# An attention and feed-forward block on eight cores: the first stage rebuilt, with modulation on VectorE, keys and values ahead of queries, and products grown block by block

## The chip, the cores and the metric

One Trainium2 chip (trn2), eight cores, one program on all of them. The time is device microseconds of the slowest core for one execution of the whole program; lower is better.

## The reference, cut to what matters

```python
mod = (silu(c) @ wmod).reshape(2, 6, 1, 1024)            # c: 2 x 1024, wmod: 1024 x 6144
sa, ca, ga, sb, cb, gb = (mod[:, i] for i in range(6))
ga = (2 * (ga >= 0) - 1) * maximum(abs(ga), 0.25)        # the same for gb
h = layernorm(x) * (1 + ca) + sa                         # x: 2 x 2048 x 1024, float32
Q, K, V = rope(h @ Wq), rope(h @ Wk), h @ Wv             # 32 query heads, 8 key and value heads, 32 wide
x = x + ga * (softmax(causal(Q @ K.T / sqrt(32))) @ V) @ Wo
h = layernorm(x) * (1 + cb) + sb
x = x + gb * (h @ W.T + b + routed_lora(h))              # one of four ranks by a softmax gate
```

Everything is float32. The kernel keeps that accuracy by splitting each operand of the large products into a high part (rounded to fp32r) and a low part (the rest), and by adding three products: high by high, high by low, low by high.

## The kernel before, in words

Each core takes one of the two batch elements and 512 of its 2048 query rows (every fourth row, so that the causal work is even). It computes the queries of its own 512 rows, and the keys and values of all 2048 rows. The program has three stages.

**First stage: normalise, modulate, project.** It works on five chunks of 512 rows: the core's own rows first (chunk 0, for queries), then the four chunks of the sequence (1 to 4, for keys and values). A chunk of x (2 MB) is loaded by SyncE (`load_x`, L481), VectorE takes mean and variance (`sums_of`, `variance`, L939 to L952), GpSimd the inverse root (L654), VectorE normalises in place (`norm`, L957). TensorE transposes each of the eight 128-column blocks of it into PSUM (`turn`, L1282), ScalarE applies scale and shift twice, once as full float32 (`hf`, L761) and once as the high part (`hT`, L762), and the low part is a subtraction, for even blocks on VectorE (L962), for odd ones on GpSimd (L658). Then TensorE multiplies a whole unit at a time: a query or key unit is 128 output columns over all eight blocks, 24 matmuls 512 wide (`rot_part`, L1303), a value unit is 128 rows over all eight blocks, 24 matmuls 256 wide (`v_part`, L1320). There are 8 query units, 2 key units and 4 value units for each of four chunks. VectorE rotates queries and keys (`rotate`, L978 to L986), ScalarE makes the high part (L776), GpSimd the low part (L668), SyncE stores both to scratch in memory (`store`, L500). The query weights are split in the same way, high on ScalarE (L770), low on GpSimd or VectorE (L664, L968), in four buffers.

**The modulation** `silu(c) @ wmod` is computed on TensorE in 24 pieces of 256 columns. A piece is 1 MB of wmod that goes through one of three 8 KB-per-partition staging buffers (`stage`), which it shares with the query, key and value weights (`load_piece`, L479). For a piece, `mod_rows` (L1263) issues 16 matmuls with silu(c) stationary, VectorE copies the row out (L929), `mod_turn` (L1272) turns it into columns with 4 matmuls, and VectorE stores those (L936). Eight pieces come ahead of the first modulated rows, the other sixteen are spread over the chunks. The order on TensorE is written out by hand, so a piece that hasn't landed holds everything behind it.

**Second stage: attention**, eight groups of four heads, one key head each. The softmax shift is the exact row maximum: a ring of 4 PSUM banks takes score tiles (`max_round`, L1337) whose maxima VectorE reduces (L1053), 40 rounds for each group; the maxima of a group are turned and sent by DMA into two extra rows of its query tile (`shift_rows`, L529). The scores themselves (L1363) wait for these rows. 49 uses of the ring lie ahead of the first score (`EARLY`): they are interleaved with the last chunk's value products. Queries of a group are read from scratch by 12 DMAs (3 copies by 4 heads, `load_q`, L511) in runs of 128 bytes, keys by 3 (`load_k`, L516). SyncE's queue is in order too: in the end of the first stage it holds the loads of groups 1 and 2, then `shift_rows(0)`.

**Third stage: output product, second norm, feed-forward** (L1411, L1554 and around them). The change leaves it as it is, but for reading `mod` in a layout without the second batch column.

## Time and profile before

| What | Value |
|---|---|
| Times of three runs | 730.24, 732.63, 745.33 us |
| Median | 732.63 us |
| Span of the profiled execution, slowest core (core 3) | 731.3 us (the other cores 706.1 to 727.9) |
| TensorE busy in that span | 661.8 us (90%) |
| VectorE, ScalarE, GpSimd busy | 409.6, 285.4, 265.3 us |
| Moved by DMA | 80.72 MB, 110 GB/s in the mean |

The span goes from the first to the last instruction of core 3; the profiled execution's own time is this span with a little around it, and the median of the timed runs is 1.3 us above it. All durations below are of this one execution and this one core. The granted clock is the share of TensorE's full speed that the throttle passed in a stretch. DMA share is the mean busy share of the core's 16 DMA engines.

### The profile page before, as it was taken

The numbers are of one execution on the slowest core, as the hardware profiler recorded it, in microseconds if no ns is written. First come the engines' busy times: TensorE is split into PE (matmuls) and PEld (weight loads), VectorE is DVE, ScalarE is ACT, GpSimd is POOL, SyncE is SP. The second block draws the span as 40 slices with busy tenths as digits, with TensorE's granted clock in tenths as the row PEclk, the third lists the DMA queues.
The fourth block names the chain that finished last, engine by engine and source line by source line (L and its number), as shares of the span: only waits on it lengthen the run. The fifth ranks groups of instructions, "written<-read, shape, count | busy, mean of one in ns | idle before, by whom it ended". The sixth has DMA issues, their size and how long they took to land.

```text
span 731.3 us, 11023 instructions; the slowest of 8 cores (706.1 to 731.3 us)
## 1 busy us (share of the span) xinstructions
PE 661.8 (90%) x4380; PEld 428.5 (59%) x4380; DVE 409.6 (56%) x753; ACT 285.4 (39%) x528; POOL 265.3 (36%) x157
## 2 busy tenths in 40 slices
PE   0698699869899899899999999999999899979997
PEld 0466477748688677445454545444454455757875
DVE  3326943726345378455757676767676370756442
ACT  1134144151513300354546555555555534343220
POOL 1015725121222140243564646464645545151000
PEclk9999899988878687688899999999999989998999
DMA  8969557749667437101204040404000430850001
GB/s 226 278 215 303 198 191 216 251 116 271 172 187 207 89 96 144 17 1 31 58 6 84 3 87 2 87 2 88 1 3 1 109 139 6 253 159 1 30 31 56
DMA packets 102182, 80.72 MB, mean 110 GB/s; under 512 B 58257, under 2 KB 89361, under 8 KB 101458
## 3 DMA queue, kind: packets, MB, share of 16 engines
q1 hardware_dynamic: 102130, 80.01, 39.8%
q8 instruction: 35, 0.57, 0.4%
q14 instruction: 17, 0.14, 0.1%
HBM read 69.37 MB, written 10.49 MB: 109 GB/s over the span
## 4 chain that ended last, share of the span: by engine, by line
PE 67%; DMA 16%; POOL 4%; DVE 4%; SPq 4%; issue 2%; ACT 2%; DVEq 0%; POOLq 0%
PE ps L1363 14%; PE ps L1377 11%; PE ps L1337 9%; DMA stage<-in_wmod 9%; PE ps L1303 8%; PE ps L1554 8%; PE ps L1388 5%; PE ps L1320 3%; DMA stage_g<-in_wT 3%; PE ps L1263 3%; PE ps L1411 2%; SPq L511 2%; PE ps L1282 2%; DMA stage<-in_wq 2%; POOL w L737 2%
## 5 line engine op out<-in xcount | busy, mean ns | idle before, releaser
L1053 DVE TENSOR_REDUCE maxp<-ps 128x1 f32<-128x512 f32 (+2 forms) x320 | 182.2, 605 | 91.8 <-PE ps L1337 59.2
L861 ACT ACTIVATE probs<-ps 128x512 f32<-128x512 f32 (+1 forms) x320 | 163.9, 535 | 153.8 <-PE ps L1363 75.1
L723 POOL TENSOR_TENSOR probs<-probs,probs 128x1920 f32<-128x1920 f32 (+3 forms) x64 | 151.8, 2377 | 159.0 <-ACT probs L861 148.6
L1363 PE MATMUL ps<-qst,kst 98*128 98x512 f32 (+1 forms) x320 | 141.0, 448 | 3.7 <-DMA qst<-shift_row 2.1
L1337 PE MATMUL ps<-kst,qst 96*128 96x512 f32 (+2 forms) x320 | 130.9, 427 | 1.6 <-DVE maxp L1053 1.3
L1363 PEld LDWEIGHTS ps<-qst,kst 98*128 98x128 f32 x320 | 63.3, 199 | 82.0 <-ACT probs L861 51.8
L1377 PE MATMUL ps<-probs,v 128*32 128x512 f32 (+15 forms) x1024 | 88.5, 419 | 0.0
L1337 PEld LDWEIGHTS ps<-kst,qst 96*128 96x128 f32 x320 | 66.3, 209 | 7.6 <-DVE maxp L1053 5.6
L1263 PE MATMUL ps<-stage,silu 128*32 128x256 f32 x384 | 32.9, 471 | 36.4 <-DMA stage<-in_wmod 36.4
L658 POOL TENSOR_TENSOR hT<-hf,hT 128x512 fp32r<-128x512 f32 x20 | 25.6, 1279 | 87.0 <-ACT hT L762 87.0
L1320 PE MATMUL ps<-wv,hT 128*128 128x256 f32 x384 | 57.1, 308 | 0.0
L1320 PEld LDWEIGHTS ps<-wv,hT 128*128 128x128 f32 x384 | 54.9, 219 | 0.7
L1303 PE MATMUL ps<-hT,wq 128*128 128x512 f32 x192 | 51.6, 426 | 2.0 <-DVE hT L962 1.0
L668 POOL TENSOR_TENSOR qhl<-q,qhl 128x512 fp32r<-128x512 f32 x16 | 21.2, 1322 | 85.6 <-ACT qhl L776 85.6
L776 ACT ACTIVATE qhl<-q 128x512 fp32r<-128x512 f32 x16 | 10.1, 631 | 107.3 <-DVE q L986 107.3
L1411 PE MATMUL ps<-wo,ot 128*128 128x512 f32 x192 | 48.7, 410 | 2.3 <-DVE wo L1104 2.3
L1303 PE MATMUL ps<-hT,wk 128*128 128x512 f32 x192 | 50.1, 424 | 0.6 <-POOL hT L658 0.6
L1554 PE MATMUL ps<-w,hT_g 128*128 128x512 f32 x192 | 48.7, 410 | 0.5 <-DVE hT_g L1193 0.5
L761 ACT ACTIVATE hf<-ps,mod 128x512 f32<-128x512 f32 x40 | 31.5, 788 | 43.5 <-DVE mod L936 29.3
L1303 PEld LDWEIGHTS ps<-hT,wq 128*128 128x128 f32 x192 | 38.8, 207 | 11.0 <-POOL hT L658 1.4
L1303 PEld LDWEIGHTS ps<-hT,wk 128*128 128x128 f32 x192 | 39.7, 210 | 8.9 <-POOL hT L658 1.0
L1388 PE MATMUL ps<-probs,ones 128*32 128x64 f32 (+7 forms) x512 | 44.5, 421 | 0.0
(119 smaller groups left out, 740.4 us busy)
## 6 DMA issues: line engine op xcount, KB each, us to landing
stage<-in_wmod SPq DMA_DIRECT2D x24, 1024.0 KB, 12.1
x<-in_x SPq DMA_DIRECT2D x8, 1024.0 KB, 8.7
qst<-q_scratch SPq DMA_DIRECT2D x96, 64.0 KB, 3.0
kst<-k_scratch SPq DMA_DIRECT2D x21, 256.0 KB, 5.1
stage<-in_wq SPq DMA_DIRECT2D x4, 1024.0 KB, 13.3
q_scratch<-qhl SPq DMA_DIRECT2D x8, 512.0 KB, 3.5
k_scratch<-qhl SPq DMA_DIRECT2D x8, 512.0 KB, 5.2
stage_g<-in_wo SPq DMA_DIRECT2D x8, 512.0 KB, 3.9
```

Of the source, the lines that this page charges most:

```text
L723: nc.gpsimd.tensor_tensor(both, both, probs[second % PB][:, 2 * j + 1:NT, :, :], ALU.add).then_inc(pair_added, 1)
L861: nc.scalar.activation(probs[tile % PB][:, u0:u1, :, :].rearrange("p u h r -> p (u h r)"), s_exp[:, n % 2, 0:(u1 - u0) * P], ACT.Exp, scal ...
L1053: nc.vector.tensor_reduce(maxp[:, g % 2, u, t0 // ROUND_TILES:t0 // ROUND_TILES + 1], s_max[:, r % RING_BUFS, 0:(t1 - t0) * P], AX.X, ALU. ...
L1263: ins = nc.tensor.matmul(mod_ps[c:c + D, :], silu[:, k, :], wm[:, k, :], start=k < 4, stop=k >= KB - 4)
L1303: ins = nc.tensor.matmul(acc[:, u % 4, :], wp, hT[n % 2][:, hs, k, :], start=(k, ws, hs) == (0, 0, 0), stop=(k, ws) == (KB - 1, 1))
L1320: ins = nc.tensor.matmul(acc[:, u % 4, 0:KV], hT[n % 2][:, hs, k, a * P:(a + 1) * P], wv[:, ws, k, :], start=(k, ws, hs) == (0, 0, 0), sto ...
L1337: ins = nc.tensor.matmul(s_max[:, r % RING_BUFS, 0:(t1 - t0) * P], qst[i][0:3 * D, u, :], kst[i][0:3 * D, t0 * P:t1 * P], start=True, stop ...
L1363: ins = nc.tensor.matmul(s_exp[:, n % 2, 0:(u1 - u0) * P], kst[i][0:3 * D + 2, k * P:(k + 1) * P], qst[i][0:3 * D + 2, u0:u1, :], start=Tr ...
L1377: ins = nc.tensor.matmul(o_ps[h * D:(h + 1) * D, k * QU:TOWN], v[:, k, g * D:(g + 1) * D], probs[tile % PB][:, k:NT, h, :], start=k == 0, ...
L1388: ins = nc.tensor.matmul(den_ps[h * D:(h + 1) * D, 2 * j * QU:TOWN], ones[:, :], probs[tile % PB][:, 2 * j:NT, h, :], start=j == 0, stop=j ...
L1411: ins = nc.tensor.matmul(y1[n][:, c, :], ot[:, o_s, k, n * P:(n + 1) * P], wo[k][:, w_s, c * CH:(c + 1) * CH], start=k == first and (o_s, ...
L1554: ins = nc.tensor.matmul(bank, hT_g[:, n % 2, hs, k, :], wp, start=(j, hs, ws) == (0, 0, 0), stop=c0 is None and (j, hs) == (KB - 1, 1))
```

## The change

The first stage is written anew; the arithmetic is the same.

- **Modulation on VectorE.** The host hands wmod over transposed, in 24 pairs of 128-row blocks (1 MB, 8 KB in a row for each partition). silu(c) is spread over all partitions once: eight products of a matrix of ones with diagonal matrices, then a ScalarE copy. Each of the 48 blocks is one `scalar_tensor_tensor` of 128x1024 with an accumulated output that is a column of `mod`. Eight pairs (shift and scale of block k together) come ahead of chunk 0's rows, one block k at a time; 12 pairs are spread over chunks 1 to 3, eight blocks in each; the last 4 pairs go into the second stage (`LATE_STEP`), and so do the gates (`finish_mod`).
- **Keys and values first.** The four chunks of the sequence come first (now chunks 0 to 3), the core's own rows and the queries last. Key and value weights are loaded in three parts of 2, 2 and 4 blocks.
- **Products grown block by block.** Within a chunk, all six units grow together: in slot (chunk, k) TensorE transposes the block two slots ahead, then issues the 6 key and 12 value matmuls of block k into six PSUM banks. Own rows are transposed in the last chunk's slots 3 to 7.
- **Other engines.** From the second chunk on, ScalarE normalises x (scale and offset) instead of VectorE. Low parts are on GpSimd, but for even blocks of later chunks, which VectorE takes. x has two buffers.
- **Queries.** Eight query units of 8 pieces. Query weights are loaded one block of 512 KB at a time into four buffers; from the fifth on, each waits in SyncE's queue between the stores. The early rounds begin at piece 20 of 64. Queries are stored in runs of 128 bytes, by 4 DMAs for each unit, and read by 3 DMAs for each group in rows of 8 KB. SyncE issues `shift_rows(0)` behind the last query store and two modulation pairs.

The diff, cut to its core:

```diff
+LATE_EARLY = 12
+NPAIR = LEAD + LATE
...
+SLOTS = [(ch, k) for ch in range(NKV) for k in range(KB)]
+OWN_TURNS = (0, 0, 0, 1, 1, 1, 2, 3)
...
+LATE_AT = {(ch, k): n for ch in (1, 2, 3) for k, n in zip(range(3, KB), (1, 2, 2, 2, 1))}
...
+Q_PIECES = [(m, k) for m in range(QB) for k in range(KB)]
+EARLY_FIRST = 20
...
+LATE_STEP = [NS + 5, NS + 15, NS + 25, NS + 35, 2 * NS + 8, 2 * NS + 18, 3 * NS + 8, 3 * NS + 18]
...
-    QS = nc.dram_tensor("q_scratch", (2, C, TOWN), F32, kind="Internal").ap()
+    QS = nc.dram_tensor("q_scratch", (HKV, D, 2, NT, G * QU), F32, kind="Internal").ap()
...
+                def load_pair(i):
+                    b, landed = pair_slot(i)
+                    if 4 <= i < LEAD:
+                        sp.wait_ge(mod_done, i - 4 + 1)
+                    elif LEAD <= i < LEAD + LATE_EARLY:
+                        sp.wait_ge(mod_done, i - (4 if i < LEAD + 2 else 2) + 1)
+                    elif i >= LEAD + LATE_EARLY + 2:
+                        sp.wait_ge(mod_done, i - 2 + 1)
+                    sp.dma_start(pair[b][:, :, :], io["wmodT"][i]).then_inc(pair_in[b], 16)
...
+                def load_wq(m):
+                    if m < 2:
+                        sp.wait_ge(mod_done, LEAD)
+                    elif m < WQ_BUFS:
+                        sp.wait_ge(tp_done, TURN_NO[NKV - 1, KB - 1] + 1)
+                    else:
+                        sp.wait_ge(acc_done, KV_UNITS + m - WQ_BUFS + 1)
+                    b = m % WQ_BUFS
+                    sp.dma_start(wq_full[b][:, :, :], io["wq"][m]).then_inc(wq_in[b], 16)
...
+                        for h in range(G):
+                            src = f32(qhl[h * D:(h + 1) * D, i % 2, :, :]).rearrange("d s (u r) -> d (s u) r", r=QU)
+                            dst = QS[m, :, :, :, h * QU:(h + 1) * QU].rearrange("d s u r -> d (s u) r")
+                            sp.dma_start(dst, src).then_inc(q_stored[i % 2], 16)
...
+                def load_q(g):
+                    i = rot_no(OWN, g)
+                    sp.wait_ge(q_stored[i % 2], landed_rot(i))
+                        sp.dma_start(f32(qst[g % NST][row * D:(row + 1) * D, :, :]), QS[g, :, part, :, :]).then_inc(loaded[g % NST], 16)
...
+                load_k(0)
+                for m in range(QB):
+                    if m and m + 3 < QB:
+                        load_wq(m + 3)
+                    store(OWN, m)
+                    if m < NST:
+                        load_q(m)
+                        if m:
+                            load_k(m)
+                sp.wait_ge(q_done, NROT)
+                sp.wait_ge(acc_done, NUNIT)
+                for j in range(2):
+                    load_pair(LEAD + LATE_EARLY + j)
...
+                for m in range(QB):
+                    if m == 0:
+                        low_rot(rot_no(NKV - 1, 0))
+                        weight_low(KV_SPLITS + 2)
+                        low_rot(rot_no(NKV - 1, 1))
+                        weight_low(KV_SPLITS + 3)
+                        pool.wait_ge(acc_done, KV_UNITS)
+                        pool.wait_ge(mod_done, LEAD + LATE_EARLY)
+                        pool.wait_ge(wlo_done, KV_SPLITS + WQ_BUFS)
+                        for i in range(NST):
+                            nc.gpsimd.memset(f32(kst[i][3 * D:3 * D + 2, :]), 1.0).then_inc(ones_done, 1)
+                            pool.wait_ge(ones_done, i + 1)
+                        continue
+                    low_rot(rot_no(OWN, m - 1))
+                    if m + 3 < QB:
+                        weight_low(KV_SPLITS + m + 3)
+                low_rot(rot_no(OWN, QB - 1))
...
+                def norm(ch):
+                    act.wait_ge(offset_done, ch + 1)
+                    for a in range(TT):
+                        xa = x[ch % 2][:, a, :]
+                        nc.scalar.activation(xa, xa, ACT.Identity, bias=offset[:, a:a + 1], scale=rstd[:, a:a + 1]).then_inc(xhat_done["act"], 1)
...
+                    if k == (5 if ch == 0 else 3 if ch < NKV - 1 else 2):
+                        norm(ch + 1)
...
+                    high_rot(rot_no(OWN, m - 1))
+                    if m + 3 < QB:
+                        weight_high(KV_SPLITS + m + 3)
+                high_rot(rot_no(OWN, QB - 1))
...
+                def mod_block(i, side):
+                    b, landed = pair_slot(i)
+                    block = pair_blocks(i)[side]
+                    if side == 0:
+                        dve.wait_ge(pair_in[b], landed)
+                    w_rows = pair[b][:, side, :]
+                    return nc.vector.scalar_tensor_tensor(out=w_rows, in0=w_rows, scalar=1.0, in1=silu_row[:, :], op0=ALU.mult,
+                                                          op1=ALU.mult, accum_out=mod[:, block:block + 1])
...
+                def mod_lead(k):
+                    if k == 0:
+                        dve.wait_ge(silu_spread, 1)
+                    mod_block(k, 0)
+                    stepped(mod_block(k, 1))
+                    one_plus = mod[:, KB + k:KB + k + 1]
+                    nc.vector.tensor_scalar(one_plus, one_plus, 1.0, None, ALU.add).then_inc(mod_done, 1)
...
+                for ch, k in SLOTS[KB:]:
+                    if k == 0:
+                        rotate(ch - 1, 0)
+                    lows(turns_at(ch - 1, KB - 2) + turns_at(ch - 1, KB - 1) if ch == 1 and k == 0 else [])
+                    lows(turns_at(ch, k))
+                    if k == 0:
+                        rotate(ch - 1, 1)
+                    if k in (1, 2):
+                        for a in (2 * k - 2, 2 * k - 1):
+                            ins = sums_of(ch + 1, a)
+                        if k == 2:
+                            stepped(ins)
+                            variance(ch + 1)
...
+                for piece, (m, k) in enumerate(Q_PIECES):
+                    if m and k == 1:
+                        rotate(OWN, m - 1)
+                    for r in early_at(piece):
+                        use_ring(r)
+                rotate(OWN, QB - 1)
...
+                turn(0, 0)
+                turn(0, 1)
+                for ch, k in SLOTS:
+                    for turned in turns_at(ch, k):
+                        turn(*turned)
+                    rows_ready(ch, k)
+                    keys_part(ch, 0, k)
+                    if k:
+                        keys_part(ch, 1, k)
+                    for a in range(TT):
+                        values_part(ch, a, k)
+                    if k == 0:
+                        keys_part(ch, 1, k)
+                for piece, (m, k) in enumerate(Q_PIECES):
+                    query_part(m, k)
+                    if piece == EARLY_FIRST:
+                        pe.wait_ge(v_free, NT)
+                        pe.wait_ge(h_hi, len(TURNS))
+                        pe.wait_ge(mask_done, 1)
+                    for r in early_at(piece):
+                        use_ring(r)
```

## Rows read from the trace of the kernel before

**Rows 1.** Busy time by stretch: us, then PE, PEld, DVE, ACT, POOL, clock, DMA, GB/s.

```profile
0.00:298.00 298.00, 242.63 (x1486) 191.82 (x1487) 152.23 (x302) 83.09 (x125) 79.37 (x69) 0.86 0.68 195
298.00:731.00 433.00, 419.14 (x2895) 236.68 (x2893) 257.34 (x452) 202.31 (x403) 185.93 (x88) 0.94 0.21 52
```

**Rows 2.** Chain that ended last, in order of time: start, us, what.

```profile
189.60 11.37 DMA stage<-in_wmod
...
291.43 4.82 DMA qst<-shift_row
```

**Rows 3.** TensorE in order of time, a chunk and the first score: start, us.

```profile
163.69 12.22 PE L1303 MATMUL ps<-hT,wk 128*128 128x512 f32 x48
175.74 6.57 PE L1320 MATMUL ps<-wv,hT 128*128 128x256 f32 x48
...
194.49 1.27 PE L1282 MATMUL ps<-ident,x 128*128 128x128 f32 x8
...
296.39 0.76 PE L1363 MATMUL ps<-qst,kst 98*128 98x512 f32 x1 [2.09 <-DMA qst<-shift_row]
```

**Rows 4.** Two stretches with the DMA engines nearly full; columns as in rows 1.

```profile
20.00:30.00 10.00, 8.68 (x64) 5.21 (x64) 4.10 (x9) 1.97 (x3) 0.00 (x0) 1.00 0.96 257
...
130.00:140.00 10.00, 7.92 (x74) 7.13 (x72) 6.53 (x17) 0.64 (x1) 2.30 (x2) 1.00 1.04 344
```

**Rows 5.** VectorE and GpSimd in order of time: start, us.

```profile
13.15 2.47 DVE L944 BATCH_NORM_STATS2 stats<-x 128x6 f32<-128x512 f32 x4 [1.14 <-DMA x<-in_x_own]
...
248.04 0.17 DVE L1024 SCALAR_TENSOR_TENSOR c_t<-mod 128x16 f32<-128x16 f32 x1
...
248.66 1.31 POOL L658 TENSOR_TENSOR hT<-hf,hT 128x512 fp32r<-128x512 f32 x1 [4.52 <-ACT hT L762]
...
248.75 1.26 DVE L1024 SCALAR_TENSOR_TENSOR c_t<-mod 128x16 f32<-128x16 f32 x1
...
263.89 20.83 DVE L1053 TENSOR_REDUCE maxp<-ps 128x1 f32<-128x128 f32 x40 [0.79 <-PE ps L1341]
```

**Rows 6.** Groups by shape: line, engine, count, busy us, mean ns, idle before.

```profile
L1263 PE MATMUL ps<-stage,silu 128*32 128x256 f32 x384 | 32.9, 471 | 36.4 <-DMA stage<-in_wmod 36.4
...
L762 ACT ACTIVATE hT<-ps,mod 128x512 fp32r<-128x512 f32 x40 | 31.6, 791 | 0.0
...
L944 DVE BATCH_NORM_STATS2 stats<-x 128x6 f32<-128x512 f32 x40 | 24.7, 679 | 25.3 <-DMA x<-in_x 19.0 <-DMA x<-in_x_own 6.2
...
L668 POOL TENSOR_TENSOR qhl<-q,qhl 128x512 fp32r<-128x512 f32 x16 | 21.2, 1322 | 85.6 <-ACT qhl L776 85.6
...
L664 POOL TENSOR_TENSOR wq<-stage,wq 128x1024 fp32r<-128x1024 f32 x6 | 15.1, 2530 | 0.0
...
L962 DVE TENSOR_TENSOR hT<-hf,hT 128x512 fp32r<-128x512 f32 x20 | 13.8, 692 | 29.2 <-ACT hT L762 29.2
...
L770 ACT ACTIVATE wq<-stage 128x1024 fp32r<-128x1024 f32 x8 | 8.2, 1058 | 20.1 <-DMA stage<-in_wq 20.1
...
L699 POOL MEMSET kst<- 2x2048 f32 x3 | 5.4, 1801 | 0.2
...
L968 DVE TENSOR_TENSOR wq<-stage,wq 128x1024 fp32r<-128x1024 f32 x2 | 2.4, 1222 | 0.9 <-ACT wq L770 0.9
```

**Rows 7.** One rotation on VectorE: us, busy, clock, DMA share, GB/s.

```profile
254.30:257.05 2.75, 2.61 (x5) 0.81 0.61 107
```

**Rows 8.** DMA issues: count, KB each, median us from issue to landing.

```profile
qst<-q_scratch SPq DMA_DIRECT2D x96, 64.0 KB, 3.0
...
q_scratch<-qhl SPq DMA_DIRECT2D x8, 512.0 KB, 3.5
...
stage_g<-in_wo SPq DMA_DIRECT2D x8, 512.0 KB, 3.9
```

**Rows 9.** SyncE's queue in order of time: start, us for all issues of the row.

```profile
270.00 7.77 SPq L511 DMA_DIRECT2D qst<-q_scratch  x12
277.81 1.52 SPq L516 DMA_DIRECT2D kst<-k_scratch  x3
```

876 lines of the change are left out of this document (397 added, 479 removed).

## The prediction

> **What bounds the kernel now.** I read the busy times by stretch first, cut at the first score. Behind it TensorE is busy 419 of 433 us; in front of it 243 of 298, at a mean granted clock of 0.86, with the DMA engines busy 68% [rows 1]. So the stage that the change rewrites is the loose one, and the other two are nearly full of TensorE work that stays. Then the chain of waits, for what ends late in that loose stretch: once in each chunk of keys and values it ends in a modulation piece of some 11 us that nobody could use sooner (two more like the row stand 41.8 us apart from it), and at the end in the DMA of the shift rows [rows 2]. Last the order of time on TensorE: a chunk needs 12.2 us for keys, twice 6.57 for values and four times 1.27 for transposes, 30.4 us in all at a granted clock of 0.81, and took 41.8. The first score starts at 296.4, and 731.3 - 296.4 = 434.9 us follow [rows 3]. I take these 434.9 as unchanged; the sum is for the time of the first score.
>
> **Lead-in: chunk 0, bound by DMA.** Ahead of chunk 0's last block SyncE now asks for x (2.1 MB), eight pairs (8.4), key and value weights (2.1) and the next x (2.1). With the DMA engines nearly full the trace moved 257 GB/s, in wmod's 1 KB runs, and 344, with x's 4 KB rows among them [rows 4]; runs are now 8 KB, and I take 300. x was there at 13.2 us [rows 5]. The rest ahead of the last pair is 12.6 MB, 42 us: 55.2 us (49.8 to 62). Behind it come, one after the other: two modulation blocks and an addition, 2 x 1.22 + 0.2; two modulations on ScalarE, 1.6; and, since ScalarE's queue holds the second chunk's normalisation there and TensorE's the transpose that needs it, four times 1.06; the transpose, 0.6; then slots 6 and 7, 3.2 us each: 70.7 us [rows 3, 6]. The start of silu (diagonals, spread, copy) hides behind the wait for x; without that cover it is some 3 us.
>
> A block's price isn't in the trace. Below is the plain two-input operation of that size, 1.22 us [rows 6]. Above: an instruction of this kind took 1.26 us where its twin took 0.17, while GpSimd had an operation of 1.31 us running [rows 5], so a block can lose an overlap with GpSimd, 1.1 us: 2.3. I take 1.22 for the lead-in, where the pair is what is late, and charge overlaps below.
>
> **Chunks 1 to 3.** TensorE: 30.4 us, as above. VectorE, for each: 4 low parts of 0.69, 8 sums of 0.68, 2 rotations of 2.75, 8 blocks of 1.22, small ones: 24 us [rows 6, 7]. A wait is new there: a chunk's third pair can be issued only when the first one's buffer is free, and is needed 3.1 us later; 1 MB lands after some 3.9 + 1.7 us (a 512 KB load, and the other half at 300 GB/s) [rows 4, 8]. So VectorE stands 2.5 us, and queued behind it are the low parts and the rotation that TensorE needs at the seam. With three overlaps of 1.1 us with GpSimd: 24 + 2.5 + 3.3 = 29.8. Both engines come out near 30; I add 1 us for the seam, where the first key part waits for half a rotation: 31.5 for a chunk (28 if the clock is full, 37.6 below). Normalising moves to ScalarE, 4 x 1.06; with 16 modulations it has some 20 of 31.5 us, so it is hidden; on VectorE it would be late. TensorE's 24 modulation pieces go (33 us busy, 36 idle ahead of them [rows 6]); those are the gain, already in the difference of 41.8 and 31.5. The last chunk also has the own rows: eight transposes, 8 x 0.64, and 3 us (0 to 8) because statistics, root and four normalisations must fit between slots 1 and 3: 8.1. Queries thus start at T0 = 70.7 + 94.5 + 8.1 = 173.3 us (155 to 195).
>
> **Queries: a loop through five queues.** TensorE needs 64 x 3 x 0.255 = 49 us [rows 3], but the later weights come too late. From the fifth unit on, a weight block is asked for behind a store on SyncE; GpSimd's queue has the low part of unit m behind the low part of weights m + 3; and the store of m waits for it. At the head, GpSimd does two low parts of keys, two of weights, three memsets and the first low part of queries: 1.6 + 1.32 + 2.53 + 1.32 + 2.53 + 5.4 + 1.32 = 16 us behind T0 [rows 6]. A store is now four DMAs of 128 KB in 128-byte runs. Issues of that run length took 0.65 us each [rows 9], and a load of half as many runs landed after 3.0, a store of 512 KB in long runs after 3.5 [rows 8]; I take 4 x 0.65 + 4 = 6.6 (5.5 to 14). Query loads, three issues, 1.5 us [rows 9]: the fifth weight block is issued at T0 + 24.1. Then a round of the loop: weights land 3.9, high 1.06, low 2.53, low part of the queries 1.32, store 6.6, two sets of three loads 3.0: 18.4 us. After two rounds, and a third without landing and loads (11.4), the last weights are issued at T0 + 72.3 and split at T0 + 79.8. The last unit with nine early rounds takes 8.8: T0 + 88.6. TensorE needed 49 us and some 13 for early rounds, so it stands idle for a good 25 us here, first at piece 20, where it wants the first group's queries, then ahead of units 6 and 7.
>
> **Tail.** Rotation 2.75, high 0.8, low 1.32, four issues 2.6, two pairs 0.8, then as before from the issue of the shift rows to the score (two issues, and 4.8 to land [rows 2]) some 5.6: 13.9. First score at 173.3 + 88.6 + 13.9 = 275.8.
>
> **Second stage.** VectorE gets eight blocks, 10 us, and the gates, 2; it is busy 257 of 433 us [rows 1], so I cost them at nothing (10 if the ring of maxima has no room for them). Loading a group's queries takes 3 issues for 12, saving SyncE some 6 us a group that nothing waits for.
>
> Sum: 275.8 + 434.9 = 710.7 of span against 731.3; with the 1.3 us between span and median, **712 us** against 732.6, 2.8% faster. Its own range is 695 to 728: landing rate, chunk and store at their nearer ends.
>
> **Rules of the skill that speak against it.** The trace has no write in runs below 512 bytes. The Trainium skill (DMA: Bandwidth & Descriptors, Specifications) says that a transfer in pieces below 512 bytes is done as read-modify-write; a store at twice my 6.6 us would make the sum 732. And no row has an operation of two float32 inputs in SBUF with an accumulated output; the Trainium skill (Vector Engine (DVE) Microarchitecture Reference, Points that are easy to get wrong) says that this shape runs at half rate with two such sources. Both are rivals below.
>
> **Rivals.**
> *A: the loop doesn't bind.* Weights and stores land sooner than their rows, or TensorE is later than I think, and queries take their 49 us with the 49 early rounds at between 0 and 0.52 us each (20.83 / 40, VectorE's pace [rows 5]), 13 in the middle. First score at 173.3 + 62 + 13.9 = 249: 685 us. For it: each link has only a median. Against: all three queues are in order, so no link can be skipped, and a round is twice a unit's time.
> *B: a block costs 2.4 us,* twice the plain operation. VectorE has 24 + 9.6 + 2.5 + 1 us a chunk, some 6 over 31.5, and 2.4 at the end of the lead-in: 712 + 3 x 6 + 2.4 = 732, no change. For it: the upper bound above is nearly there. Against: the small ones of this kind take no longer than others.
> *C, slower: the short-run store.* Its place is the loop: a store's 6.6 us stand in it three times ahead of the last weights. From 6.6 + (732.6 - 712) / 3 = 13.5 us for a store on, the change is slower than before; at 20 us it is 752. For it: 4096 runs of 128 bytes in place of 256 of 2 KB. Against: 6144 reads of that length, in twelve DMAs, took about 8 us to issue and 3 to land [rows 8, 9].
> *D: it doesn't do what it says*, modulation stays on the path: part of B, since the pairs' wait is in both.
>
> **Chances.** About what a measurement can tell from no change is 2%, 14.7 us: bounds 718 and 747. Forecast 0.50 (faster 0.33, same 0.17), A 0.22 (faster), B with D 0.15 (same 0.11, slower 0.04), C 0.13 (slower 0.11, same 0.02). Faster 0.55, same 0.30, slower 0.15. The range takes in A and B and reaches into C: 678 to 742.
>
> **What would show it.** In the profile after: the first score at 276 us; chunks of about 31.5 us on TensorE, with VectorE standing 2 to 3 us in each for a pair; queries over some 89 us with TensorE idle ahead of pieces 20, 48 and 56, its waits put down to the query load and to GpSimd's low part of the weights; blocks of 1.2 to 1.4 us; SyncE waiting for the stores. Wrong if queries run without those gaps (A), if blocks take 2.4 (B), if a store takes over 13 us (C), or if the second stage isn't within 5 us of 435 behind the first score.

## The result and the profile after

The changed kernel takes 777.0 us (median of four runs), the kernel before 738.8 on the same chip (median of four): a ratio of 1.060, 95% interval 1.053 to 1.067. It is slower by 6%; the forecast was 712 us, the range 678 to 742. Ratios and intervals, here and below, are of the fast runs of both kernels, since in some runs the cores of a die show a lower granted clock and take some per cent longer, so they can differ from the quotient of two medians. The profiled execution has a span of 773.2 us on core 5 (the others 748.5 to 773.2); rows for which no core is named are of core 5.

Busy time by stretch of the changed kernel, columns as in [rows 1], cut where chunk 1, 2, 3, the queries and the scores start on TensorE:

```profile
0.00:77.60 77.60, 42.10 (x204) 35.28 (x204) 50.62 (x90) 28.67 (x40) 32.07 (x31) 0.78 0.83 266
77.60:115.40 37.80, 27.08 (x176) 24.01 (x177) 27.84 (x44) 20.12 (x28) 18.24 (x10) 0.97 0.45 156
115.40:151.80 36.40, 28.84 (x176) 25.87 (x176) 24.00 (x45) 18.50 (x26) 10.05 (x8) 0.88 0.58 206
151.80:197.80 46.00, 35.08 (x197) 30.74 (x197) 27.25 (x48) 25.10 (x36) 13.78 (x11) 0.83 0.49 156
197.80:313.50 115.70, 66.10 (x266) 49.22 (x267) 54.23 (x100) 11.88 (x16) 32.56 (x19) 0.80 0.56 127
313.50:773.20 459.70, 431.77 (x2898) 241.26 (x2898) 280.77 (x477) 202.36 (x404) 187.87 (x88) 0.93 0.21 54
```

Against the forecast's 70.7, 31.5, 31.5, 39.6, 102.5 and 434.9 us, every stretch is longer: by 6.9 us in the lead-in, 17.6 in the three chunks, 13.2 in queries and tail, 24.8 behind the first score; 62.5 together, 773.2 against 710.7. The part that the forecast took as unchanged is the largest miss. In no stretch is an engine full but TensorE in the last.

TensorE in order of time at the ends of the chunks and at the first score:

```profile
63.43 0.45 PE L1351 MATMUL ps<-ident,x 128*128 128x128 f32 x1 [9.03 <-ACT x L826]
...
115.42 1.62 PE L1365 MATMUL ps<-hT,wk 128*128 128x512 f32 x3 [7.32 <-DVE xcos L1061]
...
151.84 1.62 PE L1365 MATMUL ps<-hT,wk 128*128 128x512 f32 x3 [6.38 <-DVE xcos L1061]
...
169.32 0.45 PE L1351 MATMUL ps<-ident,x 128*128 128x128 f32 x1 [4.84 <-ACT x L826]
...
197.79 2.69 PE L1395 MATMUL ps<-hT,wq 128*128 128x512 f32 x7 [3.04 <-DVE xcos L1061]
...
313.53 0.77 PE L1434 MATMUL ps<-qst,kst 98*128 98x512 f32 x1 [17.89 <-DMA qst<-shift_row]
```

At each seam TensorE stands for the rotation of the chunk before (xcos), 7.3, 6.4 and 3.0 us; the other cores show 5.8 to 8.9 at the first two. ScalarE and VectorE in chunk 2 tell why the rotation is late:

```profile
131.92 4.64 ACT L826 ACTIVATE x<-x,offset,rstd 128x1024 f32<-128x1024 f32 x4 [2.91 <-POOL offset L706]
```

```profile
125.81 0.69 DVE L1044 TENSOR_TENSOR hT<-h_full,hT 128x512 fp32r<-128x512 f32 x1 [3.53 <-ACT h_full L820]
...
129.53 1.22 DVE L1005 SCALAR_TENSOR_TENSOR pair<-pair,silu_row 128x1024 f32<-128x1024 f32 x1
...
137.93 0.69 DVE L1044 TENSOR_TENSOR hT<-h_full,hT 128x512 fp32r<-128x512 f32 x1 [7.18 <-ACT h_full L820]
...
139.69 2.31 DVE L1005 SCALAR_TENSOR_TENSOR pair<-pair,silu_row 128x1024 f32<-128x1024 f32 x1
...
144.52 1.63 DVE L1005 SCALAR_TENSOR_TENSOR pair<-pair,silu_row 128x1024 f32<-128x1024 f32 x1 [1.37 <-DMA pair<-in_wmodT]
...
150.40 0.72 DVE L1060 STREAM_SHUFFLE swp<-ps 128x512 f32<-128x512 f32 x1
```

VectorE is idle for 7.2 us ahead of the low part at 137.93, because its program has that low part next and ScalarE has not written the rows: ScalarE waits 2.9 us for GpSimd's root and then normalises the next chunk for 4.6 us (first fence) before it comes to them. Seven of the chunk's eight blocks come behind that low part, nearly back to back, and the rotation (the shuffle at 150.40) behind them. All 48 blocks, min/median/max:

```profile
L1005 DVE SCALAR_TENSOR_TENSOR pair<-pair,silu_row x48: 1205/1219/4176, 15.4 to 455.1; 128x1024 f32<-128x1024 f32 x48
```

The half-rate rival is out: 27 of the 48 blocks take 1.2 us. The other 21 take 1.5 to 4.2, and each of those overlaps a GpSimd operation.

The loop of the queries in SyncE's queue (as [rows 9]):

```profile
216.62 2.81 SPq L545 DMA_DIRECT2D q_scratch<-qhl  x4
222.37 1.23 SPq L552 DMA_DIRECT2D qst<-q_scratch  x3
223.65 0.42 SPq L520 DMA_DIRECT2D wq_full<-in_wq  x1
...
241.40 0.42 SPq L520 DMA_DIRECT2D wq_full<-in_wq  x1
...
261.28 0.57 SPq L520 DMA_DIRECT2D wq_full<-in_wq  x1
...
276.87 0.66 SPq L520 DMA_DIRECT2D wq_full<-in_wq  x1
...
303.93 1.10 SPq L504 DMA_DIRECT2D pair<-in_wmodT  x2
305.07 1.19 SPq L563 DMA_DIRECT2D qst<-shift_row  x2
```

The loop runs as forecast: the fifth weight block is issued 25.9 us behind the start of the queries (forecast 24.1), the rounds take 17.8, 19.9 and 15.6 (18.4, 18.4, 11.4). The page of the profile gives landing times, as [rows 8] (it is of core 6, whose span is the same; core 5 has 7.2 and 2.8):

```profile
wq_full<-in_wq SPq DMA_DIRECT2D x8, 512.0 KB, 6.8
...
q_scratch<-qhl SPq DMA_DIRECT2D x32, 128.0 KB, 2.7
```

A store in 128-byte runs lands in 2.7 us, so rival C is out.

Behind the first score, a group of heads (from one issue of its shift rows to the next) takes 38.2 us in the kernel before, from its third group on (the first 41.4, as a median over the cores). In the changed kernel the first takes 42.7 and the second 40.2 in the median, the third 40.3 us on all cores, the fourth 45.4 to 50.0, the fifth 38.9 to 54.5. VectorE, GpSimd, TensorE and the stretches around the end of the fourth group on core 5:

```profile
459.00 0.96 DVE L1114 TENSOR_SCALAR mod<-mod 128x8 f32<-128x8 f32 x1
460.00 1.21 DVE L1118 TENSOR_SCALAR e_c<-mod 128x8 f32<-128x8 f32 x1
...
461.99 2.59 DVE L1120 TENSOR_SCALAR c_t<-c_t 128x8 f32<-128x8 f32 x1
464.61 0.17 DVE L1121 SCALAR_TENSOR_TENSOR mod<-e_c,c_t 128x8 f32<-128x8 f32 x1
```

```profile
456.74 3.20 POOL L783 TENSOR_TENSOR probs<-probs,probs 128x1408 f32<-128x1408 f32 x1 [4.09 <-ACT probs L930]
459.89 1.29 POOL L766 TENSOR_TENSOR o<-o_raw,rden 128x512 f32<-128x512 f32 x1
461.94 2.61 POOL L783 TENSOR_TENSOR probs<-probs,probs 128x1152 f32<-128x1152 f32 x1 [0.77 <-ACT probs L930]
```

```profile
465.56 0.80 PE L1408 MATMUL ps<-kst,qst 96*128 96x512 f32 x1 [3.42 <-DVE maxp L1129]
```

```profile
460.00:465.00 5.00, 2.14 (x16) 0.92 (x14) 4.79 (x9) 1.87 (x4) 3.78 (x2) 0.98 0.00 0
465.00:470.00 5.00, 4.44 (x20) 1.72 (x20) 3.36 (x6) 0.60 (x1) 0.00 (x0) 0.50 0.00 0
470.00:475.00 5.00, 5.00 (x26) 2.70 (x29) 1.63 (x4) 2.59 (x5) 0.34 (x1) 0.50 0.02 5
475.00:480.00 5.00, 5.00 (x32) 2.07 (x31) 2.47 (x5) 0.87 (x2) 3.71 (x3) 0.50 0.03 3
```

The final step of the modulation works on 128x8 values, 0.17 us each. Three of its operations take 0.96, 1.21 and 2.59 us, and each ends with a GpSimd operation (456.74 + 3.20, 459.89 + 1.29, 461.94 + 2.61). Meanwhile the ring of maxima isn't served, TensorE stands 3.4 us, and its granted clock is then 0.50, the lower of its two levels (1.2 of 2.4 GHz), for 17 us, though it is busy all the time.

### The profile page after: what moved, and what is told of

Same layout as the page of the kernel before. It is cut to its first block, busy times and chain, and to the rows that moved or that the text cites. A ratio compares the mean times of both kernels' runs of the same rounds, so it can differ in the third digit from the quotient of the medians.

```text
span 773.2 us, 9997 instructions; the slowest of 8 cores (748.5 to 773.2 us)
## 1 busy us (share of the span) xinstructions
PE 633.0 (82%) x3916; PEld 407.6 (53%) x3916; DVE 463.2 (60%) x800; ACT 306.4 (40%) x549; POOL 290.9 (38%) x167
## 4 chain that ended last, share of the span: by engine, by line
PE 51%; DMA 16%; DVE 15%; ACT 6%; POOL 5%; SPq 4%; issue 3%; DVEq 0%; POOLq 0%
PE ps L1434 12%; PE ps L1448 9%; PE ps L1408 8%; DMA pair<-in_wmodT 8%; PE ps L1582 7%; DVE pair L1005 5%; PE ps L1459 4%; DMA wq_full<-in_wq 3%; PE ps L1365 2%; ACT x L826 2%; PE ps L1377 2%; DMA stage_g<-in_wT 2%; PE ps L1482 2%; SPq L545 2%; DVE maxp L1129 2%
## 5 line engine op out<-in xcount | busy, mean ns | idle before, releaser
L1129 DVE TENSOR_REDUCE maxp<-ps 128x1 f32<-128x512 f32 (+2 forms) x320 | 181.9, 601 | 130.6 <-PE ps L1408 78.7
L1434 PE MATMUL ps<-qst,kst 98*128 98x512 f32 (+1 forms) x320 | 143.8, 457 | 18.5 <-DMA qst<-shift_row 16.9
L1408 PE MATMUL ps<-kst,qst 96*128 96x512 f32 (+2 forms) x320 | 135.0, 431 | 25.3 <-DMA qst<-q_scratch 13.5
L1005 DVE SCALAR_TENSOR_TENSOR pair<-pair,silu_row 128x1024 f32<-128x1024 f32 x48 | 81.3, 1716 | 17.1 <-DMA pair<-in_wmodT 17.1
L1365 PE MATMUL ps<-hT,wk 128*128 128x512 f32 x192 | 59.8, 448 | 25.9 <-DVE xcos L1061 16.3
L1395 PE MATMUL ps<-hT,wq 128*128 128x512 f32 x192 | 60.0, 443 | 18.4 <-POOL wq L721 15.1
L711 POOL TENSOR_TENSOR hT<-h_full,hT 128x512 fp32r<-128x512 f32 x24 | 35.4, 1475 | 72.0 <-ACT h_full L820 72.0
L1351 PE MATMUL ps<-ident,x 128*128 128x128 f32 x160 | 28.8, 302 | 34.4 <-ACT x L826 16.1
L819 ACT ACTIVATE hT<-ps,mod 128x512 fp32r<-128x512 f32 x40 | 31.0, 775 | 56.5 <-PE ps L1351 30.1
L1482 PE MATMUL ps<-wo,ot 128*128 128x512 f32 x192 | 46.2, 395 | 2.3 <-DVE wo L1180 2.3
L721 POOL TENSOR_TENSOR wq<-wq_full,wq 128x1024 fp32r<-128x1024 f32 x8 | 21.1, 2639 | 61.4 <-ACT wq L835 61.4
```

The lines of the kernel that those rows point to most:

```text
L1005: return nc.vector.scalar_tensor_tensor(out=w_rows, in0=w_rows, scalar=1.0, in1=silu_row[:, :], op0=ALU.mult, op1=ALU.mult, accum_out=mod[ ...
L1129: nc.vector.tensor_reduce(maxp[:, g % 2, u, t0 // ROUND_TILES:t0 // ROUND_TILES + 1], s_max[:, r % RING_BUFS, 0:(t1 - t0) * P], AX.X, ALU. ...
L1365: ins = nc.tensor.matmul(acc_of(ch, m), wk[:, ws, k, m * P:(m + 1) * P], hT[ch % 2][:, hs, k, :], start=(k, ws, hs) == (0, 0, 0), stop=(k, ...
L1395: ins = nc.tensor.matmul(acc_of(OWN, m), wq[m % WQ_BUFS][:, ws, k, :], hT[OWN % 2][:, hs, k, :], start=(k, ws, hs) == (0, 0, 0), stop=(k, ...
L1408: ins = nc.tensor.matmul(s_max[:, r % RING_BUFS, 0:(t1 - t0) * P], qst[i][0:3 * D, u, :], kst[i][0:3 * D, t0 * P:t1 * P], start=True, stop ...
L1434: ins = nc.tensor.matmul(s_exp[:, n % 2, 0:(u1 - u0) * P], kst[i][0:3 * D + 2, k * P:(k + 1) * P], qst[i][0:3 * D + 2, u0:u1, :], start=Tr ...
```

## The experiments

Medians over the eight cores of each profiled execution, in us: first query product on TensorE, from there to the first score, from there to the end of the span, and the groups of heads (median, lowest to highest). A group runs from the issue of its shift rows to the next issue, so the seventh is the last that is measured, and it is the one called the last where its time is given below. The column behind the first score varies between kernels that are the same there, from 448.2 (changed) to 455.7 us (maxima later), so a difference of less than 8 us in it shows little.

| Kernel | Queries start | to first score | to the end | third | fourth | fifth |
|---|---|---|---|---|---|---|
| before | (first score 290.4) | | 428.6 | 38.2 | 38.2 | 38.2 |
| changed | 200.2 | 116.1 | 448.2 | 40.3 | 48.8 (45.4-50.0) | 47.9 (38.9-54.5) |
| blocks early | 187.4 | 117.4 | 448.5 | 40.3 | 47.0 | 47.8 |
| GpSimd quiet | 200.5 | 119.1 | 453.7 | 40.3 | 49.0 | 51.7 |
| weights first | 201.9 | 97.0 | 450.0 | 40.3 | 49.0 | 48.2 |
| maxima later | 202.1 | 99.5 | 455.7 | 40.3 | 49.0 | 53.5 |
| short late blocks | 201.8 | 119.0 | 445.9 | 39.2 | 47.9 (44.4-48.0) | 48.1 (40.2-51.6) |
| late in queries | 201.0 | 120.8 | 431.8 | 38.2 | 38.2 | 45.6 (38.9-53.7) |
| store late | 199.7 | 115.9 | 446.9 | 40.3 | 48.9 | 44.1 (38.2-47.8) |
| only rows | 201.4 | 116.2 | 449.3 | 40.3 | 48.9 (46.4-49.0) | 44.1 (38.1-47.8) |
| final step late | 201.5 | 117.3 | 439.1 | 40.3 | 40.9 (40.3-41.4) | 38.2 (38.1-38.2) |
| lows on VectorE | 197.2 | 117.6 | 455.0 | 40.3 | 49.0 | 52.0 |
| three moves | 184.7 | 97.0 | 438.0 | 40.3 | 40.8 | 38.2 |
| gates in rows | 180.6 | 107.3 | 427.6 | 38.2 | 38.2 | 38.2 |

### Chunks: order in VectorE's program, or contention with GpSimd

**Blocks early.** Within each chunk the blocks go into the idle time ahead of the late low part.

```diff
-LATE_AT = {... zip(range(3, KB), (1, 2, 2, 2, 1))}
+LATE_AT = {... zip(range(3, KB), (4, 0, 2, 2, 0))}
```

> The changed kernel with its 24 blocks of chunks 1 to 3 moved forward in VectorE's program: four in slot 3, none in slots 4 and 7, two each in slots 5 and 6 (before: 1, 2, 2, 2, 1 in slots 3 to 7). Nothing is left out. Theory 1 (order): the blocks bunch in slots 4 to 7 because VectorE's program stands for about 7 us at a low part that waits for ScalarE, and the key rotation of the next chunk is behind them; so TensorE waits 7.3, 6.4 and 3.0 us at the three seams and runs the next 4 us at half clock. With the blocks in that idle time the three seam waits fall to under 2 us each, chunks 1 to 3 come from 37.8, 36.4 and 46.0 us to about 32, 31 and 42, and the whole is 12 to 18 us shorter than the changed kernel (777 us), a ratio to the kernel before of about 1.04. Rival (contention): the blocks are long because GpSimd's operations run beside them; they then collide in other places, the seams keep 4 us or more, and the time falls by under 5 us. Rival (pairs): four blocks in slot 3 need two pairs early; VectorE then waits for a pair for more than 3 us per chunk, and nothing is gained.

Measured: 764.6 us, the kernel before 735.3 on that chip; ratio 1.038 (1.032 to 1.044). Queries start 12.8 us sooner. Chunk 2, seam to seam, takes 30.3 to 31.8 us on the eight cores (35.8 to 38.7 in the changed kernel); the forecast was 31.5. TensorE on the slowest core:

```profile
149.49 0.94 PE L1365 MATMUL ps<-hT,wk 128*128 128x512 f32 x3 [2.07 <-DVE xcos L1061]
...
190.42 4.87 PE L1395 MATMUL ps<-hT,wq 128*128 128x512 f32 x20 [0.42 <-DVE xcos L1061]
```

The seam waits are 2.1 us or less but at the first seam (2.3 to 5.0). Order it was; the waits for pairs didn't grow. But chunk 1 still takes 34.4 to 34.9 us on all cores (37.8 to 39.0 in the changed kernel), some 3 over the forecast.

**GpSimd quiet.** GpSimd's operations beside the blocks shrink to 8 columns, and ScalarE copies the rest: its low parts of the rows in chunks 2 and 3 (shown), its low parts of two query weight blocks in chunk 1.

```diff
+                    n = 8 if ch in (2, 3) else CH
-  nc.gpsimd.tensor_tensor(dst[:, 1, k, :], h_full[ch % 2][:, k, :], f32(dst[:, 0, k, :]), ...)
+  nc.gpsimd.tensor_tensor(dst[:, 1, k, 0:n], h_full[ch % 2][:, k, 0:n], f32(dst[:, 0, k, 0:n]), ...)
```

> The changed kernel with GpSimd's long operations taken away from beside the blocks: in chunks 2 and 3 its low parts of the rows, and in chunk 1 its low parts of the first two query weight blocks, are computed over 8 columns only (of 512, and of each 128), and ScalarE writes the other columns with a plain copy, some 0.8 us each, so that the products run on the same amount of data. The low parts of these columns are left out. Theory 1 (order): only the stretch of the blocks goes: 5 us of chunk 1 (3.42, 3.41 and 2.27 us there instead of 1.22) and 1.5 us of chunk 2; some of the seam waits stay, because the order is the same, and the first score comes 4 to 8 us sooner. Rival (contention is all of it): all blocks of the chunks take 1.22 us, the chunks fall to the forecast 31.5 us and the first score comes 15 us or more sooner. Third (no contention: the long blocks waited for something else): blocks of 2 us and more remain in chunks 1 and 2 and the time stays within 3 us.

Measured: 784.6 us beside 735.3; ratio 1.063 (1.054 to 1.073). The longest block of the chunks falls from 3.42 to 2.36 us and all of chunk 2's take 1.22 on core 4, but the queries start no sooner, and there TensorE still stands at the seam:

```profile
160.78 1.62 PE L1380 MATMUL ps<-hT,wk 128*128 128x512 f32 x3 [9.47 <-DVE xcos L1076]
```

Without that contention chunk 1 is 1.7 us shorter in the median and chunk 2 is 1.2 us longer; even the 4 to 8 us that my own theory gave it didn't come. VectorE stands for pairs instead, 2.7 to 5.5 us in chunk 1, where it stood up to 1.7. So taking contention away without the order doesn't help. What contention costs by itself the run doesn't bound, since ScalarE's added copies may have taken back some of the gain.

### Queries

**Weights first.** A weight block's buffer is free when its unit's products are done, ahead of the store that it stood behind.

```diff
-                    if m and m + 3 < QB:
-                        load_wq(m + 3)
+                    if m + WQ_BUFS < QB:
+                        load_wq(m + WQ_BUFS)
                     store(OWN, m)
```

> The changed kernel with one thing moved in SyncE's program of the query loop: query weight block m+4 is asked for before the store of unit m, not after the load of unit m. Nothing is left out. Theory 3 (the loop through five queues, as forecast): the fifth block is asked for at about 207 us and not at 223.7, the rounds of 18 to 20 us between the blocks come down to TensorE's own 9 to 12 us, TensorE's waits for weights (14.2 us on core 5) go, and the first score comes 15 to 25 us sooner; the whole falls by as much. Rival (the early maxima set the length): the query phase is filled by the early rounds of maxima between VectorE and TensorE, and the waits for weights turn into waits for maxima; the time falls by under 6 us. Rival (bandwidth): the weights take so much longer beside the stores and loads of the rows that the time stays.

Measured: 760.7 us beside 735.3; ratio 1.032 (1.026 to 1.039). From the first query to the first score 97.0 us in place of 116.1: the loop did bind. TensorE no longer waits for weights; what is left on the slowest core, beside 1.9 us for maxima:

```profile
235.25 0.44 PE L1408 MATMUL ps<-kst,qst 96*128 96x128 f32 x1 [16.11 <-DMA qst<-q_scratch]
...
300.75 0.77 PE L1434 MATMUL ps<-qst,kst 98*128 98x512 f32 x1 [17.13 <-DMA qst<-shift_row]
```

**Maxima later.** The same, with `EARLY_FIRST = 32` in place of 20.

> The changed kernel with the query weights asked for before the stores (as in the run weights first), and in addition the early rounds of maxima begin after 32 of the 64 pieces of the query products, not after 20. Nothing is left out. With the weights first, TensorE still stands 16 us at the first round, since the rows of the first query group come back from memory only then and the remaining query products are behind that round in its program. Theory 3, second part (the first round holds up products that have all they need): products of units 2 and 3 fill that wait, it falls under 5 us, and the first score comes 8 to 14 us sooner than with the weights first alone (median over cores there 298 us). Rival (the 40 rounds then stand closer together than VectorE can take them): waits for maxima grow by 5 us or more and the first score comes less than 5 us sooner. Rival (the loop still binds): waits for query weights come back in the place of the wait.

Measured: 769.2 us beside 734.5; ratio 1.054 (1.044 to 1.064). On the slowest core the 16 us fall to 7.3, waits for maxima rise from 1.9 to 7.0, and the first score isn't sooner (99.5 us behind the first query in the median). The rival holds: the rounds then stand too close for VectorE.

### Behind the first score

**Short late blocks.** `n = C if i < LEAD + LATE_EARLY else 8` columns of a block.

> The changed kernel with the eight late blocks of the second stage computed over 8 of their 1024 columns: the transfers, the waits for them and the final step of the modulation stay where they are, only VectorE's time in the blocks goes (about 10 us at 1.22 us each, more where they are stretched). Left out: 1016 columns of eight blocks of the modulation. Theory 2: in the second stage VectorE is late for the ring of maxima, TensorE pauses and its granted clock falls to 0.5 for 15 to 45 us; without the blocks the groups of 40.3 us come back to about 38.1, the groups of 48.9 and 54.5 us lose most of their excess, and the time falls by 12 to 25 us. Rival (the final step, not the blocks): the wait that empties the ring comes from the gates, which stand in line behind GpSimd's long additions; then only about 2 us for each of two or three groups comes back, the groups after the gates stay above 45 us, and the time falls by under 8 us. Rival (something else, as the transfers of the late pairs or the caches of the chip): no change.

Measured: 771.9 us beside 735.3; ratio 1.047 (1.038 to 1.055), some 5 us less than the changed kernel. The third group loses 1.1 us, the fourth 0.9, the fifth nothing. My theory, the blocks, fell; the first rival, the final step, stood. The edit took away less than it was meant to: three of the shortened blocks still take 3.0 to 3.2 us on core 5, each until a GpSimd operation ends, and the eight together 11 us, where they took 19.5. So it bounds the blocks' price from below only; the runs that move blocks and final step decide.

**Late in queries.** The last four pairs go to four buffers in the room of `wk` and `wv`, all asked for ahead of `store(OWN, 0)`; blocks and final step move into the query products.

```diff
+                    if m in (1, 2, 3, 4) and k in (2, 5):
+                        mod_late()
+                    if (m, k) == (5, 2):
+                        finish_mod()
```

> The changed kernel with the last four pairs of modulation weights loaded at the start of the query phase (into the room of the key and value weights) and their eight blocks and the final step of the modulation done on VectorE between the query units 1 to 5, so that the second stage has neither; the store of the gates to memory stays where it is, after the fifth row of shifts. Nothing is left out. So far: with the blocks cut short, the third group fell from 40.3 to 39.2 us only, and the fourth and fifth stayed at 48 us where an undisturbed group is 38.1. Theory 2a: the fourth group's 10 us come from the final step (small operations that stand behind GpSimd's long additions while the ring of maxima runs empty, then half clock); it falls to 38 to 39 us here, and so do groups 1 to 3 taken together. Theory 2b: the fifth group's 10 us come from the store of the gates (2048 pieces of 4 bytes), not from VectorE; it stays at 46 us or more. Rival: both come from VectorE's lateness and the clock behind it; then the fifth group falls to 39 us as well. The wait of 17.5 us for the first row of shifts loses the 2 MB of pairs that are asked for ahead of it, 4 to 6 us. In all 15 to 22 us shorter than the changed kernel by 2a and 2b, 25 to 32 by the rival; the added 4 MB beside the weights of the query loop may take 2 to 4 back.

Measured: 764.6 us (the kernel before 740.5 in the median, 724 to 754 on that chip, so without an interval). Groups one to four are at 38 us, and the wait for the first row of shifts falls from 17.3 to 10.9 us. From the first query to the first score it is 4.7 us more all the same: the 4 MB cost some 11 us in the query phase, where the wait for the first rows of queries goes from 13.7 to 22.9 in the median. The fifth group stays at 45.6.

**Store late** moves the store of the gates to `g == 6`; **late and store** has both edits; **store mid** has the store wait for `scores_ready, g * NS + 10` there.

> The changed kernel with only the store of the gates moved two groups later in SyncE's program, behind the seventh row of shifts, where no loads of keys or queries follow it. Nothing is left out. Theory 2b (the 4-byte store holds up what shares the queues): the fifth group falls from about 48 us to 40 or less on most cores, the fourth stays at 48; the time falls by 6 to 10 us. Rival (VectorE's lateness in the fourth group and the clock behind it): the fifth group stays above 44 us on most cores and the time falls by under 3 us. Rival (the store only moves its cost): the seventh group grows by what the fifth loses.

> Both of the two edits before this one: the last four pairs and the final step in the query phase, and the store of the gates behind the seventh row of shifts. Nothing is left out. By theories 2a and 2b all groups from the third on are at 38.1 to 38.5 us, and from the first score to the end the kernel takes what the kernel before takes, about 429 us as a median over the cores (the changed kernel: 448). In all 22 to 30 us shorter than the changed kernel, a ratio to the kernel before of 1.02 to 1.03. If a group stays above 42 us, something else of the change costs there.

> The kernel with the late pairs and the final step in the query phase, and the store of the gates neither directly behind a row of shifts nor beside loads, but in the middle of the seventh group, when the tenth of its steps of scores is ready. Nothing is left out. So far the store's 10 us went with it: with the store behind the fifth row of shifts the fifth group took 38.9 to 53.7 us, with it behind the seventh row the last group took 38 to 51, and on the slowest core TensorE stood 8.2 us for that row. Theory: the 2048 pieces of 4 bytes hold up the other transfers that are under way (the row of shifts, the rows of keys and queries), and nothing else; in the middle of a group none is, so the last group takes 38.2 to 39.5 us on all cores. Rival (the store stalls engines by itself, for instance their loading of instructions): the last group stays above 42 us on three cores or more.

Measured: store late 778.5 us; late and store 763.4 us; store mid 759.8 us, in one run that can be compared (a second took 795.4). With the store moved alone the fifth group is 38.2 to 40.4 on four cores and 47.8 on the other four, and nothing is gained. With both, all groups but the last are at 38.2 and the last takes 37.9 to 50.7; in the middle of the group, 37.5 to 44.7. On the slowest core of late and store TensorE stood:

```profile
552.47 1.13 SPq L561 DMA_DIRECT2D qst<-shift_row  x2
553.64 3.53 SPq L625 DMA_DIRECT2D gates_scratch<-mod  x2
```

```profile
566.08 0.80 PE L1430 MATMUL ps<-qst,kst 98*128 98x512 f32 x1 [8.24 <-DMA qst<-shift_row]
```

So the store has a price of its own at each of these places, up to 13 us on a core (50.7 against 37.5); store mid left three cores above 42, which is where its rival was put, so that it is not only the transfers beside it.

**Only rows** stores the gates in pieces of 32 bytes; **before rows** is the kernel before with the same edit.

```diff
-  GATES[gi, :].rearrange("(k p) -> p k", p=P)
+  GATES[gi, :].rearrange("(p k) -> p k", k=KB)
```

> The changed kernel with only the store of the gates in rows of 32 bytes, at its place behind the fifth row of shifts. Nothing is left out. Theory (store): the fifth group falls from 48 us (median over cores) to 38.1 to 40, the fourth stays at 48.8; the time falls by 6 to 10 us. Rival (VectorE's lateness in the fourth group and the half clock behind it cause both): the fifth group stays above 44 us on four cores or more and the time falls by under 3 us.

> The kernel before with only the store of the gates in rows of 32 bytes. Nothing is left out. Theory (the kernel before pays for the same store, in its first group): the first group falls from 39 to 47 us (median 41.2) to 38.1 to 39, and the time falls by 2 to 4 us, a ratio of 0.995 to 1.000. Rival (its first group is long for another reason, as the half clock after the wait for the first row of shifts): it stays at 41, and the time stays.

Measured: only rows 777.5 us beside 728.9 (ratio 1.072, 1.060 to 1.084); before rows 727.1 us beside 728.9 (1.001, 0.994 to 1.008). The rival holds for the changed kernel: the fifth group is still 47.7 or 47.8 on four cores. In the kernel before, the first group does fall, from 41.4 to 39.2 us, but the time doesn't show it. The same pause of TensorE, on two cores of the run only rows, and the stretches behind it:

```profile
476.80 0.80 PE L1412 MATMUL ps<-kst,qst 96*128 96x512 f32 x1 [3.42 <-DVE maxp L1129]
...
485.00:490.00 5.00, 5.00 (x29) 2.69 (x32) 2.92 (x7) 2.08 (x5) 3.31 (x2) 0.50 0.00 0
...
500.00:505.00 5.00, 5.00 (x32) 2.38 (x31) 2.07 (x3) 2.60 (x5) 0.46 (x1) 0.50 0.93 205
```

```profile
475.22 0.80 PE L1412 MATMUL ps<-kst,qst 96*128 96x512 f32 x1 [3.41 <-DVE maxp L1129]
...
480.00:485.00 5.00, 5.00 (x50) 2.65 (x49) 3.72 (x9) 2.75 (x7) 2.67 (x2) 1.00 0.02 6
```

All eight cores have this pause, 3.4 us each. On core 6 (first fence) the clock then stays at 0.50 for 34 us, on core 1 (second) for 3.4: groups four and five take 49.0 and 47.7 us there, 46.4 and 38.1 here. The others fall into the same classes: 34 us on cores 0, 2 and 7 (fifth group 47.7 or 47.8), 17 on cores 4 and 5 (40.4 and 40.5), 3.4 on core 3 (38.1).

**Final step late** has the 32-byte rows, and `GATE_STEP = (HKV - 1) * NS + 2`, where the ring has no maxima left.

> The run only rows (gates stored in rows of 32 bytes) with the final step of the modulation moved from the fourth group to the second step of the last, where the ring has no maxima left; the store follows it there. The eight late blocks stay in the second stage. Nothing is left out. Theory (the final step stands behind GpSimd's additions while the ring runs empty, TensorE pauses 3.4 us, and its clock then stays at one half for 5 to 30 us): the fourth group falls from 48.9 to 40.3 us, as the third, the fifth is 38.1 to 38.5 on all cores, and the time falls by 14 to 20 us against the changed kernel (777). Rival (the late blocks in the fourth group are enough to empty the ring): the fourth stays above 45 us on four cores or more, and the time falls by under 6 us.

Measured: 764.5 us, 13 less than only rows on another chip (the kernel before 744.6 in the median, 733 to 787, so without an interval). Fourth group 40.3 to 41.4 on all cores, fifth 38.1 to 38.2. The store moves with the final step here, but store late and only rows had each left the fifth group at 47.7 or 47.8 on four cores. So the final step, nine small operations, is what held both: 8 us of the fourth, and the 6 that the fifth still had in only rows.

### Lead-in

**Lows on VectorE**: the low parts of chunk 0 go to VectorE, each behind the next pair's blocks.

> The changed kernel with the eight low parts of chunk 0 computed by VectorE instead of GpSimd, each after the following pair of blocks. Nothing is left out. In the lead-in a block beside GpSimd's low part takes 2.1 to 2.3 us, one without 1.21 (core 5, blocks at 29.5 to 56.5 us), and GpSimd's low part itself 1.9 to 2.2 instead of 1.26. Theory (contention sets the lead-in): blocks and low parts no longer meet; VectorE spends 0.7 us more per low part and 1 to 2 us less per pair, all 16 blocks of the lead-in take 1.22 us, and chunk 1 starts 4 to 7 us sooner (77.6 us on core 5), the forecast being 70.7; the whole is 4 to 7 us shorter. Rival (the landing of the pairs sets it): the time saved turns into waits for the pairs, and chunk 1 starts less than 2 us sooner. Rival (the normalised rows of chunk 1 set it: TensorE stands 9 us for ScalarE's L826 at 63 us): the low parts come sooner but the wait stays, and chunk 1 starts less than 3 us sooner.

Measured: 775.3 us beside 734.5 (ratio 1.061, 1.053 to 1.069). Chunk 1 starts 3.7 us sooner (median 75.0 against 78.7), less than the theory's 4 to 7 and more than either rival's; the first score comes 2.3 us sooner, the end no sooner that could be measured.

### All together

**All four** is blocks early, weights first, late in queries, store late. **All again** has the pairs one by one behind the loads of the loop, the maxima at piece 32, the store in mid-group, the low parts on VectorE; **gates in rows** adds the 32-byte rows, **no lows** takes the two edits that brought nothing out again. **Three moves** is final step late, blocks early and weights first.

> All edits that take a cause away, in one kernel: blocks of chunks 1 to 3 early in the slot, query weights asked for before the stores, last pairs and final step in the query phase, store of the gates behind the seventh row of shifts. Nothing is left out. If the causes are separate their gains add: first stage 12 us (blocks early) and 18 us (weights first), second stage and first row of shifts 24 us: 54 of 777 us, so about 723 us, a ratio to the kernel before of 0.985 (0.96 to 1.00). If they share an end (the early maxima, or the loads of 4 MB beside the weights), under 40 us come back and the ratio stays above 1.00.

> All edits together, with what the runs before taught: blocks of chunks 1 to 3 early, query weights before the stores, maxima from the 32nd piece, the four late pairs loaded one by one behind the loads of the query loop (not all ahead of it, where the first round waited 28.7 us for its rows) with their blocks and the final step between units 4 and 7, the store of the gates in the middle of the seventh group, the low parts of chunk 0 on VectorE. Nothing is left out. If the gains add to the run with four edits (about 740 us): rows of the first query group 12 to 20 us, store 5 us, lead-in 4 us: 712 to 722 us, a ratio to the kernel before of 0.96 to 0.985. If the spaced loads hold up the loop again, or VectorE is late for the maxima, 730 us or more.

> The kernel with all edits, and the gates stored with the eight values of a partition side by side (2 times 128 pieces of 32 bytes in the place of 2 times 1024 of 4); the two products with the gates in the last stage read them in that order. Nothing is left out. Theory (the number of small pieces is what costs): no core has a last group over 38.5 us (two of eight had 42 and 45 us), and the time falls by 2 to 6 us, a ratio to the kernel before of 0.985 to 0.995. Rival (any store there stalls the engines): two cores or more stay above 41 us and the time stays. Rival (reading the gates in steps of 32 bytes is slow on VectorE): the last stage grows by more than it saves.

> The kernel with all edits and the gates in rows, without the two edits that brought nothing by themselves: the low parts of chunk 0 are back on GpSimd and the early maxima begin at piece 20. Nothing is left out. If these two bring nothing here either, the time is within 2 us of the kernel with the gates in rows. If the first matters once the other waits are gone, chunk 1 starts 4 us later and so does the end; if the maxima matter, TensorE stands 14 us or more at the first round, where it stood 7.7 us, and VectorE's maxima hold it less than the 14.8 us they did.

> The same with the two edits of the first stage that paid: blocks of chunks 1 to 3 early, query weights before the stores. Nothing is left out. If the three causes are separate (15, 19 and 14 to 20 us alone), 777 becomes 723 to 729 us and the ratio to the kernel before 0.99 to 1.01; the second stage after its second group takes 40.3 us for two groups at most. If they overlap, 735 us or more.

Measured, each beside the kernel before on its chip:

- all four 741.0 and 740.5 us (no interval);
- all again 727.7 and 734.5 (ratio 0.997, 0.993 to 1.000);
- gates in rows 724.8 and 728.9 (1.006, 1.002 to 1.010);
- no lows 726.0 and 728.9 (1.000, 0.996 to 1.004);
- three moves 730.9 and 744.6 (no interval).

All four and all again missed their forecasts of about 723 and of 712 to 722 us. On its slowest core all four stood 28.7 us at the first round of maxima, behind the 4 MB (weights first 16.1); with the pairs spaced it is 15 to 22 us with the maxima from piece 20 on (no lows) and 5 to 9 from piece 32 on (gates in rows). Those two edits nearly cancel each other: without them the queries start 6.0 us later (186.6 against 180.6) and take 5.2 us less to the first score (102.1 against 107.3). With gates in rows no core has a group over 38.5 us (last group 37.5 to 37.6). The causes add: alone, blocks early, weights first and final step late gave 12.4, 16.3 and 12.5 us against the changed kernel's 777.0, and three moves gives 46.1. Repaired, the change is level with the kernel before, not ahead of it.

## Why the prediction was wrong, point by point

**The step that failed most is "Second stage: I cost them at nothing".** It looked at VectorE's busy share, 257 of 433 us [rows 1]; what counted was the longest time that the ring of maxima goes unserved. The stretch behind the first score grew by 24.8 us. The 2 us of gates took 6 (459.0 to 464.8) and through TensorE's pause and the clock behind it some 10 (final step late: 13 us of the time, 10 of the stretch behind the first score). The row that warned was among those read: an operation on 128x16 values that took 1.26 us where its twin took 0.17 [rows 5]; I charged that price to the blocks in the chunks and not to the nine small operations. The late blocks have a price too. Costed at 10 us of VectorE, the eight took 19.5, three of them over 4 us beside a GpSimd operation; and gates in rows, which has neither blocks nor final step behind the first score, is 11.5 us shorter there than final step late (427.6 and 439.1), close to the 10 named for a ring without room. The Trainium skill (SBUF — State Buffer, Who interferes with whom) says that a VectorE operation in a two-port mode, or with two SBUF inputs against a GpSimd operation that reads SBUF, shares one pair of ports with GpSimd, and that whoever comes second waits for the whole of the other's instruction. The trace agrees: the 2.59 us operation on 8 columns ends with GpSimd's of 2.61.

**Chunks 31.5: the larger wait was left out.** I had VectorE stand 2.5 us for a pair; in chunk 2 it stood 1.6 to 4.5 on the eight cores, and on core 5 7.2 more for ScalarE's rows, with the blocks bunched behind. "So it is hidden", of normalising on ScalarE, looked at busy time again: the rows stand behind it in ScalarE's queue. "1 us for the seam" was 7.3, 6.4 and 3.0, and a stretch at half clock behind each. The sum of the work was right for chunk 2: with the blocks ahead of the low part it takes 30.3 to 31.8 us. Chunk 1 takes 34.4 to 34.9 even so, and the last 40 to 42, where 39.6 was forecast. The overlaps with GpSimd were there: in the changed kernel, on core 5, they lengthen the blocks by 5.4, 1.5 and 2.4 us in chunks 1 to 3, 3.3 forecast for each. They aren't what makes the seams of chunk 2; whether they are what is left in chunk 1 isn't shown.

**Lead-in 70.7: 77.6.** The last block ended at 57.7, by my sum at 57.8, and that was luck. The last of these pairs landed at 50.9 on core 5 (50.5 to 57.6 on the eight cores), where 55.2 was forecast. No block of the lead-in behind the one at 38.45 waits for a pair on this core, because VectorE is late itself: eight of the 16 blocks, taken at 1.22 us, took 2.1 to 2.3 beside GpSimd, and the last two started 4.5 us after their pair was there:

```profile
38.45 2.24 DVE L1005 SCALAR_TENSOR_TENSOR pair<-pair,silu_row 128x1024 f32<-128x1024 f32 x1 [3.22 <-DMA pair<-in_wmodT]
...
55.38 1.21 DVE L1005 SCALAR_TENSOR_TENSOR pair<-pair,silu_row 128x1024 f32<-128x1024 f32 x1
```

So "bound by DMA" holds on this core up to the ninth block only. Lows on VectorE, which takes the overlaps away, starts chunk 1 3.7 us sooner in the median. The steps behind the last block were off too. ScalarE waited 2.6 us for GpSimd's root, which stands behind the last low part, and slot 6, taken at 3.2 us, took 5.5 at half clock after TensorE's 9.0 us of waiting:

```profile
62.05 4.63 ACT L826 ACTIVATE x<-x,offset,rstd 128x1024 f32<-128x1024 f32 x4 [2.63 <-POOL offset L706]
```

```profile
63.40:70.00 6.60, 4.67 (x13) 3.23 (x14) 0.00 (x0) 4.73 (x5) 0.00 (x0) 0.50 0.62 205
```

Own rows: the 3 us stall was 4.8.

**Queries and tail: right in mechanism, 13 us short in size.** The loop through the queues bound as described, and undoing it gave 19 us (forecast: a good 25 of idle time). Weights landed in 6.8 us, not 3.9; the last round was 15.6, not 11.4; and in the tail two pairs ahead of the shift rows cost 6.4 us of landing where I counted their issue, 0.8. Rival A, that the loop doesn't bind, is out by the same run.

**Rivals B and C.** Blocks of 1.22 us refute B. The Trainium skill (Vector Engine (DVE) Microarchitecture Reference, Points that are easy to get wrong) says that such an operation runs at half rate with two sources in SBUF that aren't bf16; the 1.22 us, as long as the plain operation [rows 6], differ from that, and the measurement decides. C is out as well: a store in 128-byte runs landed in 2.7 us. Where small pieces did cost is the store of the gates, in pieces of 4 bytes. "The trace has no write in runs below 512 bytes" overlooked it, for the kernel before has the same store, in its first group. The forecast took it over unpriced, though the change moves it from there to behind a row of shifts and ahead of loads.

**What stays open**: why the clock comes back after 3.4 us on one core and after 34 on another; how the 4-byte store holds the engines up; and how the repaired kernel could come nearer to the forecast. In gates in rows the queries start at 180.6 us (forecast 173.3) and take 107.3 to the first score (102.5), which comes at 287.7 in the median, hardly sooner than the 290.4 of before. Within these 107.3 us TensorE stands 6.8 us for the first rows of queries, 15.6 for maxima and 13.0 for the first rows of shifts; what of that another order could save was not tried.

## What to carry to other kernels

A stage that is nearly full of TensorE work has no free engine time to give away: ask not for an engine's busy share but for the longest stretch that its consumer's buffers can bridge, and price each small operation at the longest operation of the engine that it shares ports with. In an in-order queue, put work that nobody waits for into the wait in front of it, not behind the operation that waits; here that was worth 12 us with three numbers changed. A request whose buffer is already free should not stand behind one that still waits.

## What the runs showed of the hardware that wasn't expected

The same 3.4 us pause of TensorE, in the same program (only rows), was followed by 3.4 us at the lower clock on two cores, 17 us on two and 34 us on four, with TensorE busy throughout; between the ends this made a difference of 12 us over two groups. A VectorE operation on 8 columns took 0.17 us alone and 2.59 beside a GpSimd addition. 2048 pieces of 4 bytes held a core up by as much as 13 us, the same bytes in 256 pieces of 32 on none of the eight cores of gates in rows. Where the traces have the landing, the 4-byte store took 11 to 16 us, the 32-byte one 1.4 to 1.7 in gates in rows and only rows, but 7 to 17 in before rows.
